# Splitting a mixing product into three fp32r passes and reordering the fill-in work of a four-layer graph network

## The diff under test

The mixing product takes three fp32r passes: ACT copies `hwb` and `poly2` to high parts, DVE subtracts for low parts, and PE runs 12 fp32r matmuls in place of 4 fp32 ones (8 records). The first group of edge pairs, 4 long, becomes two groups, 1 and 3 long; tile 0 of the weighing is put on PE behind the score vectors, and all later slots move on by one tile. Pairs are dealt anew among DVE, ACT and POOL, the splits of `wr` and `wl` on ACT move, POOL's low parts of `wl` wait for DVE's last high part of layer 2, and in attention two DVE pieces trade places.

```diff
-    WEIGHED = [(0, 4), (4, 7), (7, 9), (9, 13), (13, PAIRS)]
+    WEIGHED = [(0, 1), (1, 4), (4, 7), (7, 9), (9, 13), (13, PAIRS)]
...
+        hwb_part = [part[:].rearrange("p (t a) n -> p t (a n)", t=NT) for part in xT_part]
+        poly2_part = cube_part
...
@@ POOL @@
-            pool.wait_ge(S["srclo_ok"], 1)
-            scaled_pairs(src_lo, src_hot, ew_lo, "srclo_ok", 1, 4, 5)
+            pool.wait_ge(S["srchi_ok"], 1)
+            pool.wait_ge(S["srclo_ok"], 2)
+            scaled_pairs(src_hot, src_hot, ew_hi, "srchi_ok", 1, 1, 2)
             largest_scores(1)
-            scaled_pairs(src_lo, src_hot, ew_lo, "srclo_ok", 1, 5, 7)
+            scaled_pairs(src_hot, src_hot, ew_hi, "srchi_ok", 1, 2, 4)
             largest_scores(2)
-            pool.wait_ge(S["srchi_ok"], 1)
-            scaled_pairs(src_hot, src_hot, ew_hi, "srchi_ok", 1, 4, 6)
+            pool.wait_ge(S["dstw_ok"], 2)
+            scaled_pairs(dst_hot, dst_hot, ew_scale, "dstw_ok", 2, 4, 6)
             largest_scores(3)
-            scaled_pairs(src_hot, src_hot, ew_hi, "srchi_ok", 1, 6, 7)
-            pool.wait_ge(S["dstw_ok"], 2)
-            scaled_pairs(dst_hot, dst_hot, ew_scale, "dstw_ok", 2, *WEIGHED[2])
+            scaled_pairs(dst_hot, dst_hot, ew_scale, "dstw_ok", 2, 6, 7)
             scaled_pairs(src_lo, src_hot, ew_lo, "srclo_ok", 2, *WEIGHED[2])
             scaled_pairs(src_hot, src_hot, ew_hi, "srchi_ok", 2, *WEIGHED[2])
...
-            low_weights(wl_s, wl_part, "wl_hi", "wl_lo", KT, last=2)
-            pool.wait_ge(S["h_lo"], NT)
-            low_weights(wl_s, wl_part, "wl_hi", "wl_lo", KT, first=2)
+            pool.wait_ge(S["h_hi1"], 1)
+            low_weights(wl_s, wl_part, "wl_hi", "wl_lo", KT)
...
@@ ACT @@
+            low_tiles(2, 3)
             for t in range(NT):
                 act.wait_ge(S["poly1_ok"], t + 1)
...
-            low_tiles(2, 4)
+            act.wait_ge(S["hwb_ok"], 1)
+            nc.scalar.copy(hwb_part[0][:, 0, :], hwb[:, 0, :]).then_inc(S["hwb_hi"], 1)
+            act.wait_ge(S["prod1_pe"], 1)
+            for t in range(NT):
+                act.wait_ge(S["poly2_ok"], t + 1)
+                nc.scalar.copy(poly2_part[0][:, t, :], poly2[:, t, :]).then_inc(S["poly2_hi"], 1)
+            low_tiles(3, 4)
+            act.wait_ge(S["hwb_ok"], 2)
+            nc.scalar.copy(hwb_part[0][:, 1, :], hwb[:, 1, :]).then_inc(S["hwb_hi"], 1)
...
-            split_wr(0, 3)
+            split_wr(0, 1)
...
-                if t == 0:
-                    split_wr(3, 4)
             first_deviation(1)
             layernorm_act(1)
-            split_wl(0, 2)
+            split_wr(1, 2)
...
             nc.scalar.activation(tuT[:], bank[3][0:SW, 0:N], ACT.Identity, bias=score_bias[:]).then_inc(S["tuT_ok"], 1)
+            split_wr(2, 4)
...
-            split_wl(2, 4)
+            split_wl(0, 4)
...
             act.wait_ge(S["srclo_ok"], 3)
-            low_tiles(9, 13)
+            low_tiles(7, 13)
@@ DVE @@
-            low_scores(0, 3)
+            low_scores(0, KT)
+            (bias_terms moved here)
             (marked = count matrix + eye; reciprocal of sd)
-            low_scores(3, KT)
-            (bias_terms was here)
...
-            target_part(0)
+            dve.wait_ge(S["hwb_hi"], 1)
+            nc.vector.tensor_tensor(hwb_part[1][:, 0, :], hwb[:, 0, :], hwb_part[0][:, 0, :].bitcast(F32), ALU.subtract
+                                    ).then_inc(S["hwb_lo"], 1)
+            for t in range(NT):
+                dve.wait_ge(S["poly2_hi"], t + 1)
+                nc.vector.tensor_tensor(poly2_part[1][:, t, :], poly2[:, t, :], poly2_part[0][:, t, :].bitcast(F32), ALU.subtract
+                                        ).then_inc(S["poly2_lo"], 1)
             dve.wait_ge(S["hw_pe"], 2)
             (hwb of tile 1)
+            dve.wait_ge(S["hwb_hi"], 2)
+            (hwb_part[1] of tile 1)
+            target_part(0)
             high_part(0)
...
             sources_first(0)
             for dt in range(NT):
                 masked_source(6, dt)
+            project_1_out(1)
             sources_first(1)
-            project_1_out(1)
             for dt in range(NT):
                 masked_source(7, dt)
-            for h in range(2, 5):
+            for h in range(2, 6):
                 sources_first(h)
             denominators(0)
             attention_out(0, 0)
-            sources_first(5)
+            sources_first(6)
             attention_out(0, 1)
-            for h in range(6, H):
-                sources_first(h)
+            sources_first(7)
...
+            target_part(3)
             for j in range(2):
-                dve.wait_ge(S["dstw_ok"], 3)
-                scaled_part(dst_hot, dst_hot, ew_scale, "dstw_ok", *WEIGHED[3 + j])
+                dve.wait_ge(S["dstw_ok"], 4)
+                scaled_part(dst_hot, dst_hot, ew_scale, "dstw_ok", *WEIGHED[4 + j])
...
             high_part(3)
-            scaled_part(src_lo, src_hot, ew_lo, "srclo_ok", *WEIGHED[4])
             high_part(4)
+            scaled_part(src_lo, src_hot, ew_lo, "srclo_ok", *WEIGHED[5])
+            high_part(5)
@@ PE @@
+            def mix(k, t, i):
+                pe.wait_ge(S["poly2_lo" if i == 1 else "poly2_hi"], k + 1)
+                pe.wait_ge(S["hwb_lo" if i == 2 else "hwb_hi"], k + 1)
+                last = nc.tensor.matmul(bank[MIX + t][:], poly2_part[i == 1][:, k, t * P:(t + 1) * P], hwb_part[i == 2][:, k, :],
+                                        start=(k + i == 0), stop=(k == NT - 1 and i == 2))
+                if k == NT - 1 and i == 2:
+                    last.then_inc(S["mix_pe"], 1)
             pe.wait_ge(S["poly2_ok"], NT)
-            for t in range(NT):
-                for k in range(NT):
-                    if t == 0:
-                        pe.wait_ge(S["hwb_ok"], k + 1)
-                    last = nc.tensor.matmul(bank[MIX + t][:], poly2[:, k, t * P:(t + 1) * P], hwb[:, k, :], start=(k == 0), stop=(k == NT - 1))
-                last.then_inc(S["mix_pe"], 1)
+            for i in range(3):
+                for t in range(NT):
+                    mix(0, t, i)
+            for t in range(NT):
+                for i in range(2):
+                    mix(1, t, i)
+            for t in range(NT):
+                mix(1, t, 2)
...
             score_vectors(0, KT)
+            weigh_edges(0, 1)
...
-            project_1(0, 0, 1)
+            project_1(0, 0, 2)
...
             source_rows(2)
-            project_1(0, 1, 2)
...
-            weigh_edges(0, 1)      (in attention)
+            weigh_edges(1, 2)
...
-            weigh_edges(1, 10)
+            weigh_edges(2, 11)
             transpose_h(2, "h2T_pe")
-            weigh_edges(10, 12)
+            weigh_edges(11, 13)
...
-            weigh_edges(12, 15)
+            weigh_edges(13, 16)
...
-                    weigh_edges(15 + m, 16 + m)
-            weigh_edges(18, ET)
+                    weigh_edges(16 + m, 17 + m)
+            weigh_edges(19, ET)
```

More of the change, by code:

```diff
@@ L224, in gnn_program @@
                      "ld_cols", "ld_a", "ld_wsT", "node1_ok", "node_ids", "eye_ok", "eyew_ok", "pick_ok",
-                     "zero_ok", "bits_ok", "ew_ok", "hot_ok", "srchi_ok", "counted", "dstw_ok", "srclo_ok",
+                     "zero_ok", "bits_ok", "ew_ok", "hot_ok", "srchi_ok", "dstw_ok", "srclo_ok",
                      "counts_pe", "cnt_act", "cntT_pe", "cntT_ok", "d_ok", "dT_pe", "sym_ok", "dinv_ok", "rsum_ok", "y2s_ok", "dw3_hi", "dw3_lo", "cube_hi", "cube_lo", "linear_ok",
                      "prod1_pe", "poly1_ok", "poly1_hi", "poly1_lo", "prod2_pe", "poly2_ok", "mask_ok", "rdeg_ok", "rdegb_pe", "cntmean_ok",
-                     "h0T_pe", "hw_pe", "hwb_ok", "mix_pe", "mixrelu_ok", "sum0_ok", "nmean0_ok",
+                     "h0T_pe", "hw_pe", "hwb_ok", "hwb_hi", "hwb_lo", "poly2_hi", "poly2_lo", "mix_pe", "mixrelu_ok", "sum0_ok", "nmean0_ok",
                      "sq0_ok", "v_pe", "v_zero", "bias_dot_ok", "bias_ok", "h0T_ok", "h1T_pe", "h1T_hi", "h1T_lo", "ws_hi", "ws_lo", "wr_hi", "wr_lo",
@@ L235, in gnn_program @@
                      "bnsd_ok", "bnsh_ok", "y_ok", "yT_pe", "weighed_pe", "mat_hi", "mat_lo", "h_hi0", "h_hi1", "h_lo", "agg3_pe",
-                     "agg3_hi", "agg3_lo", "l3_pe", "x_ok", "warm_ok", "stored", "dve_own", "pool_own"):
+                     "agg3_hi", "agg3_lo", "l3_pe", "x_ok", "stored", "dve_own", "pool_own"):
             sem(name)
         for layer in range(4):
-            for name in ("sd", "nmr", "h_act", "h_dve") + (("mv",) if layer else ()) + (("sum", "nmean", "sq") if layer else ()):
+            for name in ("sd", "h_act", "h_dve") + (("mv", "nmr") if layer else ()) + (("sum", "nmean", "sq") if layer else ()):
                 sem(f"ln{layer}_{name}")
@@ L405, in _ @@
             act.wait_ge(S["zero_ok"], 1)
-            nc.scalar.activation(warm[:], eps_s[:], ACT.Sqrt).then_inc(S["warm_ok"], 1)
+            nc.scalar.activation(warm[:], eps_s[:], ACT.Sqrt)
```

(19 more changed lines are left out.)

## What the kernel has to compute

```python
# x: (256, 512); 4352 edges (src, dst), self loops included; all fp32
h = relu(layernorm(x));  x = x + L0(h);  h = relu(layernorm(x));  x = x + L1(h)
h = relu(layernorm(x));  x = x + L2(h);  h = relu(layernorm(x));  x = x + L3(h)

def L0(h):                      # diffusion, 3 steps
    cur = h @ W + b;  out = dw[0] * cur
    adj = zeros(256, 256); adj[src, dst] = 1; adj[dst, src] = 1
    adj = adj + eye; adj = adj / max(adj.sum(1, keepdims=True), 1)
    for i in range(3):
        cur = adj @ cur;  out = out + dw[i + 1] * cur
    return relu(out)

def L1(h):                      # graph attention, 8 heads of 64
    for each head: Wx = h @ Ws + Wb
        s = leaky_relu(Wx[dst] @ a[:64] + Wx[src] @ a[64:] + a_b)
        out = segment_sum(segment_softmax(s, dst) * Wx[src], dst)
    return heads side by side

def L2(h):                      # mean of neighbours, then a norm over the nodes
    r = relu(mean_nb(h) @ W_l.T + b_l + h @ W_r.T)
    return (r - mean(r, 0)) * rsqrt(var(r, 0) + eps) * gamma + beta

def L3(h):                      # weighted neighbours
    return segment_sum(h[src] * edge_weight, dst) @ weight.T
```

## Baseline

| what | value |
| --- | --- |
| median of the timed runs | 102.45 us |
| profiled execution, its own time | 102.1 us |
| its span | 100.3 us |
| busy share of PE, DVE, ACT, POOL | 93%, 75%, 63%, 42% |
| granted TensorE clock | full throughout |
| chain that ended last, by engine | PE 61%, DVE 25%, ACT 7%, issue 4% |
| the last unbroken stretch of PE in that chain | 60.93 to 87.58 us |
| 16 edge tiles of weighing in it (L930 x64) | 7.27 us |
| fp32 product of 512 columns: two matmul records, starts apart | 0.43 us each |
| fp32r product of 512 columns (L896): one record, starts apart | 0.23 us |

### Profiler output for the unedited kernel

One profiled execution on the slowest core, in us unless ns is written; L12 is line 12 of the kernel. 1 busy time (PEld: TensorE's weight loads), 2 busy tenths in 40 slices (PEclk: granted clock), 3 DMA queues, 4 the chain that ended last, 5 costly groups with the idle time before them and its releaser, 6 DMA issues.

```text
span 100.3 us, 1839 instructions
## 1 busy us (share of the span) xinstructions
PE 93.0 (93%) x648; PEld 74.6 (74%) x648; DVE 75.2 (75%) x204; ACT 62.9 (63%) x143; POOL 42.1 (42%) x50
## 2 busy tenths in 40 slices
PE   5999999889999979998989999999999999989980
PEld 2378666356369748877979878999999988687960
DVE  3899995999939868998498699991997499075050
ACT  3876953659677965999997187699038665032000
POOL 6008997004300397799899991940000000810000
PEclk9999999999999999999999999999999999999999
DMA  2999999991000000000000000000000000000005
GB/s 57 243 372 414 349 384 391 378 383 55 0 3 0 0 0 0 0 0 7 0 0 0 10 0 0 0 0 0 7 3 0 0 0 0 7 0 0 0 0 209
DMA packets 5001, 8.20 MB, mean 82 GB/s; under 512 B 1024, under 2 KB 1408, under 8 KB 4992
## 3 DMA queue, kind: packets, MB, share of 16 engines
q1 hardware_dynamic: 4704, 7.57, 21.6%
q10 hardware_dynamic: 288, 0.52, 1.5%
HBM read 7.56 MB, written 0.52 MB: 81 GB/s over the span
## 4 chain that ended last, share of the span: by engine, by line
PE 61%; DVE 25%; ACT 7%; issue 4%; DVEq 0%; ACTq 0%
PE banks L930 11%; PE banks L913 8%; PE banks L1104 7%; PE banks L1004 6%; PE banks L1139 6%; PE banks L1146 6%; PE banks L1172 4%; PE banks L905 4%; DVE prod L752 4%; PE banks L1039 3%; DVE x L775 2%; DVE probs L759 2%; PE banks L951 2%; PE banks L941 2%; DVE h L588 1%
## 5 line engine op out<-in xcount | busy, mean ns | idle before, releaser
L930 PE MATMUL banks<-src_hot,dst_hot 128*128 128x256 f16 x68 | 15.8, 275 | 0.0
L930 PE MATMUL banks<-src_lo,dst_hot 128*128 128x256 f16 x68 | 15.8, 274 | 0.0
L360 POOL TENSOR_TENSOR w_low<-w_l,w_high 128x512 fp32r<-128x512 f32 x2 | 2.6, 1281 | 19.3 <-DVE h_low L602 19.2
L277 POOL CAST ew_hi<-ew_man 128x34 f16<-128x34 f32 x1 | 7.2, 7159 | 5.5 <-DVE ew_exp L646 5.5
L913 PE MATMUL banks<-dst_hot,src_hot 128*128 128x256 bf16 x68 | 9.0, 283 | 0.0
L1104 PE MATMUL banks<-wx,probs 128*128 128x65 f32 x64 | 8.2, 275 | 0.7 <-DVE wx L785 0.4
L913 PEld LDWEIGHTS banks<-dst_hot,src_hot 128*128 128x128 f16 x68 | 6.8, 100 | 2.8 <-issue 1.5
L306 POOL TENSOR_TENSOR wr_low<-w_l,wr_high 128x512 fp32r<-128x512 f32 x4 | 5.1, 1284 | 8.5 <-DVE v_all L732 8.3
L1104 PEld LDWEIGHTS banks<-wx,probs 128*128 128x128 f32 x64 | 7.7, 191 | 1.3 <-DVE wx L785 0.7
L487 ACT ACTIVATE w_l<-prod,tu 128x256 f32<-128x256 f32 x16 | 7.1, 500 | 1.8 <-DVE zmax L752 1.8
L951 PE MATMUL banks<-w_l,prod 128*128 128x512 f32 x16 | 8.0, 591 | 0.0
(11 more groups left out here) (206 smaller groups left out, 256.2 us busy)
## 6 DMA issues: line engine op xcount, KB each, us to landing
w_l<-in_w SPq DMA_DIRECT2D x1, 1024.0 KB, 6.9
w_l<-in_ws SPq DMA_DIRECT2D x1, 1024.0 KB, 9.1
probs<-in_ws_T SPq DMA_DIRECT2D x1, 1024.0 KB, 11.3
w_l2l<-in_wl_T SPq DMA_DIRECT2D x1, 1024.0 KB, 13.3
w_l<-in_w_T SPq DMA_DIRECT2D x1, 1024.0 KB, 14.9
w_l<-in_wr_T SPq DMA_DIRECT2D x1, 1024.0 KB, 7.0
rows_s<-in_rows SPq DMA_DIRECT2D x1, 514.0 KB, 9.9
x<-in_x ACTq DMA_DIRECT2D x2, 256.0 KB, 3.4
```

The source lines that it names most:

```text
L277: nc.gpsimd.tensor_copy(ew_hi[:], ew_man[:]).then_inc(S["pool_own"], 1)
L930: last = nc.tensor.matmul(halves(2)[:, half, :], dst_hot[:, e // 2, half * P:(half + 1) * P, e % 2], part[:, e // 2, :, e % 2], start=(e + ...
```

## Timing with the edit

The kernel now needs 0.55% more time.

The change made the kernel about half a per cent slower: 102.42 us median (102.04 to 103.69, 20 runs) against 101.83 us (101.58 to 102.5, 20 runs) for the kernel before, a ratio of 1.0055 with a 95% interval of 1.0033 to 1.0078. Measured again beside the experiments it was 102.46 us against 102.33, ratio 1.0022 (0.9992 to 1.0052). The forecast was 101.2 us.

The account below looks back on a forecast made before the run. Serial DVE and ACT chains (layer 0, norms) alternate with PE-bound stretches, the last from 60.93 to 87.58 us. Terms -0.3, -0.15, -0.5, -0.6, -0.45 and +0.8 sum to -1.2: 101.2 us, range 100.2 to 102.3.

Parts of the forecast that it names:

- mixing product: Layer 0: 2.8 us behind the second half of hwb become about 2 us, hwb 0.4 later; -0.3 with low score weights.
- attention: PE's two waits shrink: wx comes one 0.6 us operation earlier, probs of head 5 ahead of the denominators; -0.5 us.
- feature norm: Tail: ACT's low tiles grow from 8 to 12, DVE's high parts begin 1.8 us later, PE waits for y; +0.8 us.
- low score weights: Layer 0: moved into DVE's idle time before the counts, giving 0.25 us within the -0.3.
- ACT's copies: ACT's two wl copies leave the way to the transposes: -0.15 us.
- norm of layer 2: POOL's wl_low waits until after the 1.40 us tensor_scalar (0.55 in layer 1), so transposes come 0.6 us earlier: -0.6 us.
- one edge tile fewer: Tail: one edge tile fewer in the stretch that PE bounds, 7.27/16: -0.45 us.
- worst case: Feature norm the full 1.8 us late for PE, and mixing handovers between ACT, DVE and PE eating layer 0's gain: 102.6 us.

## Afterwards

### Why the prediction was wrong

The forecast was 1.2 us faster; the kernel became slower, by 0.6 us in one measurement and 0.1 us in another, and by 0.3 us between the two traces. The main cause is two losses that the reordering made in the tail, around layer 2, each by what stands on DVE: the low parts of h, the normed features that are multiplied in split form, cost 0.51 us because POOL's work on the weights wl of layer 2 now runs beside them, and the feature norm cost 0.69 us because it stands behind scaling work for the edges that starts later. With POOL's work held back and the last scaling put behind the norm, and everything else of the change kept, the kernel took 101.23 us: 1.2 us under the changed kernel and 0.9% under the kernel before (ratio 0.9907). Only the first of the two was missing from the forecast.

The forecast's terms can be set against the two traces, where they add up to +0.29 in place of -1.2:

| term | forecast | traces |
| --- | --- | --- |
| up to attention: mixing product, low score weights, ACT's copies | -0.45 | +0.08 |
| attention | -0.5 | -0.27 |
| norm of layer 2, up to the first product with wr | -0.6 | +0.24 |
| feature norm | +0.8 | +0.69 |
| one edge tile fewer | -0.45 | -0.45 |

**The norm of layer 2, forecast -0.6, came out at +0.24 over that stage.** This step failed, and it is the largest part of the miss. Its first half held: with POOL's low parts of wl moved behind it, DVE's `tensor_scalar` fell from 1.40 to 0.55 us. Two things were missed.

- The saving was put too high. The first aggregation matmul came only 0.27 us earlier relative to the end of attention (-0.46 less -0.19). PE transposes the first tile's h meanwhile, so of DVE's 0.85 us only PE's short gap between the two tiles was to be had: the eight transposes took 1.36 us before and 1.09 after.
- The moved work was not followed to its new neighbour. The kernel before held POOL's last two low parts of wl back until DVE had made the low parts of h, and the change dropped that wait. POOL now starts its 7 us of `wl_low` 0.4 us into DVE's `h_low`, which grew from 1.29 to 2.39 us, and the aggregation's second pass waits for it: +0.51 us up to the first product with wr, the other weights of layer 2. With POOL held back until `h_low` is done and nothing else altered, `h_low` took 1.30 us and the kernel 101.94 us, 0.52 less.

The traces and the diff allowed this sum: the trace before already showed what POOL's operation does to a DVE operation beside it, and the diff showed the next neighbour.

The Trainium skill, page "SBUF — State Buffer", section "Who interferes with whom", says that a DVE instruction with two SBUF inputs contends with a GpSimd instruction that reads SBUF. The trace agrees: `h_low`, with h and `h_high` as inputs, had one operation of 1783 ns against 0.69 us, while `xT_low`, whose first input is a PSUM bank, took 1.27 us for two beside the same POOL work, as little as `h_low` without it (1.30).

**The feature norm, forecast +0.8, came out at +0.69, by the way that was forecast.** ACT now makes 12 low tiles of the edge weights in place of 8, DVE's three scaled parts, which wait for them, start 1.8 us later, the statistics of the relu stand behind them on DVE, and PE waits for the normed features. With the last two scaled parts put behind the norm, the statistics began 0.04 us after the relu of the first block had ended and the kernel took 101.65 us, 0.8 less.

**The mixing product, forecast -0.3 together with moving the low score weights, gave nothing.** By the forecast's own figures the sum would have been about -0.65: six matmul records of 2.8 us behind the second half of hwb, the projected features, give way to 2 us, hwb itself comes 0.4 us later, and the low score weights give 0.25. Why it put -0.3 it doesn't say.

What it had wrong is the path behind the second half of hwb. It named a copy on ACT, a subtraction on DVE and two matmuls, 2 us in all. The trace has the copy (26.53 to 27.15), then six matmuls, since four that need only the high part also follow it; DVE's subtraction ended at 27.87 and the last two matmuls began at 28.30, so nothing waited for the subtraction. It also left out the relus: in the kernel before ACT makes the first (27.70) while PE still works on the second product and only one follows it, now both follow, 1.27 us in place of 0.69. From the end of the second half of hwb to the end of the second relu it took 3.63 us before and 3.57 after. The 0.4 us of delay that the forecast gave hwb itself was 0.07, as DVE's scaling of edges, which had stood ahead of it, moved away. With the mixing product alone back in fp32, the second relu ended at 29.68 in place of 30.06 and the kernel took 102.17 us, 0.3 less: against the same order of work in fp32 the three passes cost 0.3 us.

**Of the 0.25 us from the low score weights 0.08 was left, since DVE had too little idle time before the counts.** In the changed kernel's trace the edges landed later (DVE's first use of them at 3.35 us, before at 2.73), and the four low parts with the bias terms filled DVE to 16.34, where it had begun on the counts at 16.16. DVE's next step that waits for PE's transposes of the counts, `sym`, began at 17.83 for 17.91. The idle time of one execution was taken for a property of the kernel; there is only one trace of the kernel before, so how often its edges land so early is open.

**ACT's wl copies, forecast -0.15, gave nothing.** Without them ACT waited 0.46 us for the transposes on PE, and its next operation began at 33.88 us against 33.83 before. They had ended just when the transposes did.

**Attention, forecast -0.5, gave -0.27** (+0.08 to -0.19). The first move worked: PE's first attending product came at 45.67 for 45.94. The mis-sized term is the second, PE's wait for probabilities: it moved to the last heads (0.26 us before 54.69, where it had been 0.32 before 52.55), as the output of half 0 stands between them on DVE.

**One edge tile fewer in the tail, forecast -0.45, was right:** the difference fell from +0.74 at the last transposes of the features to +0.29 at the end of the weighing.

The forecast's own worst case, 102.6 us, lies close to the measured 102.4 partly by luck. Its half about the mixing chain's handovers came true, but its other half, a feature norm late by the full 1.8 us, did not (0.69), and the collision at `h_low` was not in it.

The range of 100.2 to 102.3 also stood on three timings with a median of 102.45; over 20 runs the kernel before has 101.83, so the forecast began 0.6 us too high. From 101.83 the same sum would give 100.6, further from the result, so this doesn't explain the miss.

### What to carry to other kernels

When work is moved out of the way of one operation, look at which operation of the other engine it now stands beside, and where that one's inputs lie. When background work grows on one engine, follow its in-order consumers up to the next operation that something critical waits for, and put the background part with the latest deadline behind that operation. A cheaper product that needs prepared operands is worth its saving only if the preparation of the operand that comes last fits into a wait, and only if what follows the product can still start on its first half early; here an estimated 0.6 us less on PE (12 matmuls at 0.23 us for 8 at 0.43) gave a result 0.4 us later than fp32 in the same order.

### What the runs showed of the hardware

The same fp32 operation on DVE was slowed by POOL or not, depending on where its inputs lie: `h_low` 1.30 us for two operations without POOL's `wl_low` beside it and 2.39 with it, `xT_low` from a PSUM bank 1.27 us beside it. Two matrices in SBUF are not needed for it: the `tensor_scalar` on h, which reads one, took 1.40 us beside POOL and 0.55 without. POOL pays too: in the changed kernel its `wl_low` operations took 1411 to 2162 ns, where `wr_low`, with DVE on PSUM or idle, took 1279 to 1300.

TensorE's clock fell in some executions though PE had hardly been idle. In the profiled execution of 103.69 us, PE had last been idle for 0.53 us, up to 27.40 us, and worked through the score vectors (48 columns each) from 29.03 us without a gap, and the granted clock was 0.50, the 1.2 GHz level of the two, from 32.5 to 34 us. Windows of that execution, with the granted clock as the third value from the end:

```profile
30.00:32.50 2.50, 2.50 (x24) 2.50 (x24) 2.31 (x9) 2.06 (x7) 0.00 (x0) 0.98 0.01 3
32.50:34.00 1.50, 1.50 (x9) 1.29 (x9) 1.50 (x3) 1.03 (x2) 0.00 (x0) 0.50 0.00 0
34.00:36.00 2.00, 2.00 (x13) 2.00 (x11) 0.48 (x3) 0.85 (x2) 1.49 (x2) 0.54 0.00 0
36.00:38.00 2.00, 1.87 (x13) 1.41 (x12) 1.66 (x3) 1.97 (x4) 1.06 (x1) 1.00 0.00 0
```

The eight transposes of layer 1 took 1.91 us there and 1.09 at full clock, and the first score operation stood at 39.48 us, not 38.20. The kernel before has executions with a mean clock of 0.98 as well, and they are hardly longer: ten of 102.22 to 102.61 us, against a median of 102.21 at full clock in the same measurement, where the changed kernel has 102.98 and 103.41 against 102.42. What sets the clock down here was not tested.
